# A sine-scored attention layer on one core: where three small products, a tanh and the first loads stand in the queues

## The chip, the core and the metric

The kernel runs on one core of one Trainium2 chip. PE (TensorE) multiplies matrices into PSUM, ACT (ScalarE) evaluates functions such as sine, sigmoid and tanh, DVE (VectorE) does elementwise work, POOL (GpSimd) some small steps, and SP (SyncE) issues the transfers. Each engine works off its own queue in order and waits on semaphores. The metric is device time in microseconds of one execution, median of three runs.

## The reference, cut to what matters

Sixteen rows (batch entries) of 512 tokens with 128 features go through a half-weighted feed-forward, an attention whose scores are sums of five sines, and a second half-weighted feed-forward:

```
x = x + 0.5 * ffn(layernorm(x))
x = x + attn(layernorm(x))
x = x + 0.5 * ffn(layernorm(x))

def attn(x):                      # 16 heads of 8 features
    q, k, v = (x @ W.T + b for each of q, k, v), split into heads
    sim = q k^T / sqrt(8) / (abs(temperature) + 0.1)
    scores = sum over 5 frequencies f of alpha[h, f] * sin(2 pi sim / f + phi[h, f])
    w = sigmoid(scores);  w = w / (sum(w) + 1e-10)
    out = (w @ v) @ Wo.T + bo
    return layernorm(out) * gamma + beta

def ffn(x):
    return tanh(x @ weight @ aux_weight1 @ aux_weight2 + bias)
```

For each row, 16 heads x 5 frequencies x 512 x 512 sines are evaluated; that is the bulk of the work.

## The kernel before

A row b is worked in two halves of eight heads (units 0 to 7 of `acc`). The argument of the sine, already reduced to turns, comes out of PE: for each head and frequency one product of a 64-partition key tile `kt` and a query tile `qt`. Both hold split parts (high and low) of the values, so that the product rounds away whole turns. An angle block is 128 keys x 512 queries, four blocks make one sine tile m, and a half has 40 sine tiles (`order()`: two heads of a pair take turns, frequency by frequency). An angle set s is two blocks in two PSUM banks; sine tile m is sets 2m and 2m+1, and a half has 80 sets. Three sets are in flight (six banks). Banks 6 and 7 (`BK_A`, `BK_B`) serve everything else.

ACT (`sines`, L927) turns each set into sines in the ring `sins`, which has six slots of one sine tile. DVE (`add_sines`, L1262) scales and adds the tiles of frequencies 1 to 4 into `acc`: 32 additions a half, as frequency 0 is taken in with frequency 1. ACT waits for `b_fma` before it overwrites a ring slot. After the 80 sets of a half ACT evaluates eight sigmoids (L934) in place in `acc`. PE then multiplies them with the values (`attend`, L665), and DVE copies the result (`copy_pv`, L1144) to `o_sb`.

Everything else of the layer stands between these. On PE, `beside_first_half` and `beside_second_half` put one small product behind each of a few angle sets: transposes of the normalised x (from set `X_T_FROM`) and of x1 (`X1_T_FROM`) and x2 (`X2_T_FROM`), the feed-forward products (`X_FF_FROM`, `X2_FF_FROM`), values, keys, queries, and the output projection. Each first waits for DVE's copy of its input. On DVE, `first_half(m)` and `second_half(m)` put the copies ahead of the addition of sine tile m. On ACT, the tanh of row b+2's first feed-forward (L946) and that of row b-1's last one (L940) stand between the sines and the sigmoids of a half. SP (`row` of the sync block) loads the head pairs two ahead, stores the images and moves results.

The order is written out by hand; a loop runs rows 1 to 13, and rows 0, 14 and 15 are straight code. Keys and queries of a row are split by DVE (`split`, L1087 to L1108) into `q_hi`, `q_lo`, `k_sp`, written by SP to an image in memory (`write_image`, L374 and L381) and read back pair by pair in the layout of `qt` and `kt` (`load_pair`, L399 and L403). Rows 0 and 1 (`first_...` functions) get their first feed-forward in the setup; their x1 tiles lie in `acc` units 7 and 6 and are stored by SP (L414). DVE waits for these stores (`f_stx`) at m = 10 of row 0, before it writes to those units.

## Time and profile before

| | |
|---|---|
| median of three runs | 3200.96 us (3200.16 to 3202.55) |
| the profiled execution | 3202.55 us, span 3200.8 us |
| ACT busy | 2994.3 us, 94% of the span |
| DVE busy | 2755.1 us, 86% |
| PE busy | 2314.6 us, 72% |
| DMA engines, mean busy share | 40.8% |
| granted TensorE clock, mean | 0.904 |

Busy time is the union of an engine's instructions. ACT overlaps the end of one call with the start of the next, so that a call lists 1311 ns and costs less. Idle time of an engine counts only where the engine that sets the pace waits for it.

### The profile page before, as it was taken

The page shows a single profiled execution, that of the slowest core. Times are in us where ns is not written, and L with a number is a line of the kernel's source. Part 1 is how long each engine was busy: PE and PEld are TensorE (multiplying, and loading weights), DVE is VectorE, ACT ScalarE, POOL GpSimd, SP SyncE. Part 2 cuts the span into 40 slices and gives each one's busy share as a digit, 9 for nine tenths or more (in the row PEclk, how much of TensorE's full clock was granted, in tenths as well). Part 3 has the DMA queues.
Part 4 walks back from the last instruction along what each step waited for, and adds up shares of the span by engine and source line. Part 5 has one row for each costly group of instructions (what it writes and reads, how often), then busy time and mean ns, then how long its engine had stood idle before and what let it go on. Part 6 is the DMA issues. An engine that isn't in the chain of part 4 may idle for free.

```text
span 3200.8 us, 33098 instructions
## 1 busy us (share of the span) xinstructions
PE 2314.6 (72%) x8193; PEld 1057.4 (33%) x8193; DVE 2755.1 (86%) x2413; ACT 2994.3 (94%) x2951; POOL 86.5 (3%) x77
## 2 busy tenths in 40 slices
PE   3777777777777877677877777777778776778774
PEld 2333333333333333233333334333333332333331
DVE  3998898988889989889888989889898898898785
ACT  1999999999999999999999999999999999999995
POOL 1000000000000000000000000000000000000000
PEclk7999998999898988999988989988989889899997
DMA  4443344433444434445333444344444344454320
GB/s 116 121 132 88 94 116 115 115 93 91 109 105 117 112 84 102 105 108 127 93 92 97 110 120 112 92 94 110 105 117 109 82 101 102 112 128 102 87 63 19
DMA packets 93014, 327.74 MB, mean 102 GB/s; under 512 B 23787, under 2 KB 24818, under 8 KB 70258
## 3 DMA queue, kind: packets, MB, share of 16 engines
q1 hardware_dynamic: 92914, 326.78, 40.8%
q14 instruction: 83, 0.68, 0.1%
q8 instruction: 17, 0.28, 0.0%
HBM read 219.23 MB, written 103.55 MB: 101 GB/s over the span
## 4 chain that ended last, share of the span: by engine, by line
ACT 43%; issue 35%; PE 11%; DVE 8%; SPq 1%; DMA 1%; ACTq 1%; DVEq 0%; POOL 0%; POOLq 0%
ACT sins L927 27%; ACT acc L934 12%; DVE acc L1262 7%; PE ps L657 6%; PE ps L665 4%; ACT L934 1%; PE ps L595 1%; ACTq L925 1%; ACT L940 1%; ACT L946 1%; PE ps L586 1%; DMA x_scratch<-acc 1%; SPq L381 0%; PE ps L590 0%; ACT hc L940 0%
## 5 line engine op out<-in xcount | busy, mean ns | idle before, releaser
L927 ACT ACTIVATE sins<-ps 128x1024 f32<-128x1024 f32 x2560 | 2363.0, 1311 | 98.5 <-PE ps L657 96.2
L657 PE MATMUL ps<-qt,kt 128*128 128x512 f32 x5120 | 1884.5, 458 | 425.7 <-ACT sins L927 334.7
L1262 DVE SCALAR_TENSOR_TENSOR acc<-acc,ratio,sins 128x2048 f32<-128x2048 f32 x768 | 1754.0, 2344 | 7.0 <-ACT sins L927 6.9
L657 PEld LDWEIGHTS ps<-qt,kt 128*128 128x128 f32 x5120 | 815.1, 196 | 1343.5 <-ACT sins L927 1190.5
L1262 DVE SCALAR_TENSOR_TENSOR acc<-sins,ratio 128x2048 f32<-128x2048 f32 x256 | 591.0, 2345 | 72.4 <-ACT sins L927 71.9
L665 PE MATMUL ps<-acc,v_s 128*32 128x512 f32 x2048 | 318.5, 741 | 323.7 <-ACT acc L934 322.4
L934 ACT ACTIVATE acc<-acc,alpha_s 128x2048 f32<-128x2048 f32 x256 | 488.0, 1989 | 0.4
L1144 DVE COPY o_sb<-ps 128x512 f32<-128x512 f32 x64 | 44.2, 691 | 255.2 <-ACT sins L927 153.4
L665 PEld LDWEIGHTS ps<-acc,v_s 128*32 128x32 f32 x2048 | 55.5, 120 | 576.7 <-ACT acc L934 451.5
L927 ACT ACT_TABLE_LOAD x32 | 41.1, 1283 | 43.0 <-PE ps L657 42.5
L586 PE MATMUL ps<-cst,hc 128*128 128x128 f32 x64 | 24.4, 391 | 68.1 <-DVE hTa L1176 58.4
L869 POOL TENSOR_TENSOR rs<-var,mhalf 128x8 f32<-128x8 f32 x17 | 27.8, 1636 | 1689.7 <-DVE var L993 1689.7
L590 PE MATMUL ps<-bias_r,ones_r 2*128 2x512 f32 x48 | 26.7, 557 | 43.5 <-DVE wa L1170 30.2
L1091 DVE SCALAR_TENSOR_TENSOR q_lo<-xq,s_f,q_hi 128x512 fp32r<-128x512 f32 x80 | 58.0, 741 | 0.0
L607 PEld LDWEIGHTS ps<-wvT,hT 128*128 128x128 f32 x256 | 48.7, 193 | 11.1
L867 POOL TENSOR_TENSOR rs_x<-var_x,mhalf 128x4 f32<-128x4 f32 x14 | 14.1, 1008 | 1327.4 <-DVE var_x L993 1327.4
L987 DVE TENSOR_SCALAR wa<-xa,mv_x,rs_x 128x128 f32<-128x128 f32 x56 | 15.5, 339 | 33.6 <-ACT sins L927 33.6
L607 PE MATMUL ps<-wvT,hT 128*128 128x64 f32 x256 | 42.8, 251 | 0.0
L934 ACT ACT_TABLE_LOAD x32 | 41.1, 1283 | 0.6
L601 PE MATMUL ps<-hTa,wqk 128*128 128x256 f32 x120 | 38.2, 400 | 4.4 <-DVE xk L1073 4.4
L940 ACT ACTIVATE hc<-ps 128x512 f32<-128x512 f32 x16 | 9.6, 597 | 33.7 <-PE ps L595 33.5
L1087 DVE TENSOR_SCALAR q_hi<-xq,s_f 128x512 fp32r<-128x512 f32 x80 | 39.2, 490 | 0.0
(124 smaller groups left out, 695.7 us busy)
## 6 DMA issues: line engine op xcount, KB each, us to landing
qt<-q_image SPq DMA_DIRECT2D x512, 320.0 KB, 5.9
q_image<-q_hi SPq DMA_DIRECT2D x64, 640.0 KB
kt<-k_image SPq DMA_DIRECT2D x256, 128.0 KB, 6.8
k_image<-k_sp SPq DMA_DIRECT2D x192, 128.0 KB
q_image<-q_lo SPq DMA_DIRECT2D x32, 640.0 KB
oT_scratch<-o_sb SPq DMA_DIRECT2D x256, 16.0 KB
hc<-oT_scratch SPq DMA_DIRECT2D x16, 256.0 KB, 2.7
xc<-x_scratch SPq DMA_DIRECT2D x16, 256.0 KB, 2.8
```

Source lines behind the costliest of these rows:

```text
L586: return nc.tensor.transpose(ps[:, bank, P * t:P * (t + 1)], src[:, t, :], ident)
L601: mm = nc.tensor.matmul(ps[:, bank, cols], wqk[:, n, :], src[:, cols], start=True, stop=True)
L607: mm = nc.tensor.matmul(ps[:, bank, VH * t:VH * (t + 1)], hT[:, P * t:P * (t + 1)], wvT[:, VH * half:VH * (half + 1)], start=True, stop=True)
L657: mm = nc.tensor.matmul(ps[:, (s % SETS) * BANKS_SET + i, :], kt[:, slot, a, P * kb:P * (kb + 1)], qt[:, slot, f, :], start=True, stop=True)
L665: mm = nc.tensor.matmul(ps[R * g:R * (g + 1), bank, :], v_s[:, t, q * G + g, :], acc[:, (q % QPH) * G + g, L * t:L * (t + 1)], start=(t == ...
L927: act.activation(ring[:, at:at + hi - lo, :], ps[:, bank:bank + hi - lo, :], ACT.Sin, scale=-TWO_PI_DOWN).then_inc(b_sin, 1)
L934: act.activation(acc[:, u, :], acc[:, u, :], ACT.Sigmoid, scale=alpha_s[:, h, NF - 1:NF]).then_inc(b_sig, 1)
L940: act.activation(hc[:, :, :], by_token(BK_B), ACT.Tanh).then_inc(c_th, 1)
L1087: nc.vector.tensor_scalar(q_hi[:, f, :], xq[:, :], s_f[:, f:f + 1], None, ALU.mult).then_inc(b_step, 1)
L1091: nc.vector.scalar_tensor_tensor(out=q_lo[:, f, :], in0=xq[:, :], scalar=s_f[:, f:f + 1], in1=q_hi[:, f, :].bitcast(F32), op0=ALU.mult, op ...
L1144: nc.vector.tensor_copy(o_sb[:, slot, :], ps[:, (BK_B, BK_A)[slot], :]).then_inc(b_o, 1)
L1262: ins = nc.vector.scalar_tensor_tensor(out=acc[:, unit, :], in0=before, scalar=ratio[:, h, f - 1:f], in1=sins[:, m % SINS, :], op0=ALU.mul ...
```

## The change

The kernel already has three sets of two angle banks. The change has these parts:

- ACT: the tanh of each half stands behind the first sigmoid instead of ahead of all eight.
- PE and DVE: most of the small products stand behind later angle sets, and the copies they need ahead of other additions. In a first half the copy of row b-1's last product and the normalisation stand at m = 1 (2 before) and the copy of x transposed at 7 (10). In a second half they are at 1 (2), 5 (8), 20 (18) and 27 (25).
- The start: pairs 0 and 1 of row 0 no longer come from the image. SP copies the constants and the queries, ACT the keys, from the split arrays into `qt` and `kt`, eight partitions at a time. Both image halves are written behind that, and then x1 is stored. The constant tile `q_const` is filled by ACT, not DVE. The second normalisation of row 1 stands behind the split of row 0, and its transposes behind the values.

```diff
+            def first_pair_constants(pair):
+
+                for a in range(2):
+                    h = 2 * pair + a
+                    for c in range(2):
+                        to = slice(P // 2 * a + R * c + 3 * HD, P // 2 * a + R * (c + 1))
+                        sp.dma_start(qt[to, pair, :, :].bitcast(F32).rearrange("r f l -> r (f l)"),
+                                     q_const[HD * h:HD * (h + 1), :, :].rearrange("r f l -> r (f l)")).then_inc(b_first[pair], 16)
+                        sp.dma_start(kt[to, pair, a, :].bitcast(F32), k_const[0:HD, c, :]).then_inc(b_first[pair], 16)
+
+            def first_pair_queries(pair):
+
+                for a in range(2):
+                    h = 2 * pair + a
+                    hi, lo = (t[HD * h:HD * (h + 1), :, :].bitcast(F32).rearrange("r f l -> r (f l)") for t in (q_hi, q_lo))
+                    for c in range(2):
+                        for at, src in ((0, hi), (1, lo), (2, hi)):
+                            to = P // 2 * a + R * c + HD * at
+                            sp.dma_start(qt[to:to + HD, pair, :, :].bitcast(F32).rearrange("r f l -> r (f l)"), src).then_inc(b_first[pair], 16)
+
+            sp.wait_ge(s_ones, 5)
+            first_pair_constants(0)
+            first_pair_constants(1)
+            sp.wait_ge(b_step, SPLIT_STEPS)
+            first_pair_queries(0)
+            first_pair_queries(1)
+            for slot in range(2):
+                sp.sem_inc(b_ld[slot], PAIR_DMAS * 16)
             write_image(0, 0)
+            write_image(0, 1)
             sp.wait_ge(b_cst, IMAGE_CONSTS * 16)
-            sp.wait_ge(s_ones, 5)
-            load_pair(0, 0)
-            load_pair(0, 1)
-            write_image(0, 1)
+            sp.wait_ge(b_img[0], IMAGE_DMAS * 16)
             for r in range(FIRST):
                 sp.wait_ge(f_xb[r], 1)
                 sp.dma_start(x1_d[r], px[r]).then_inc(f_stx[r], 16)
...
                     if at % PAIR_BLOCKS == 0:
+                        if isinstance(b, int) and b == 0 and pair < 2:
+                            pe.wait_ge(b_first[pair], FIRST_DMAS * 16)
                         pe.wait_ge(b_ld[slot], (b * PAIRS_HALF + pair // 2 + 1) * PAIR_DMAS * 16)
...
-            X_T_FROM, X_FF_FROM, V1_FROM, OUT_FROM = (set_of(m * BLOCKS) for m in (5, 13, 18, 29))
-            X1_T_FROM, X2_T_FROM, V0_FROM = (set_of(m * BLOCKS) for m in (4, 9, 13))
-            X2_FF_FROM, KEYS_FROM, QUERIES_FROM = (set_of(m * BLOCKS) for m in (17, 22, 28))
+            X_T_FROM, X_FF_FROM, V1_FROM, OUT_FROM = (set_of(m * BLOCKS) for m in (6, 15, 18, 33))
+            X1_T_FROM, X2_T_FROM, V0_FROM = (set_of(m * BLOCKS) for m in (4, 12, 16))
+            X2_FF_FROM, KEYS_FROM, QUERIES_FROM = (set_of(m * BLOCKS) for m in (20, 27, 35))
...
+            def first_pair_keys(pair):
+
+                act.wait_ge(s_ones, 5)
+                for a in range(2):
+                    h = 2 * pair + a
+                    for c in range(2):
+                        for at, n in ((0, 2 * c), (1, 2 * c), (2, 2 * c + 1)):
+                            to = P // 2 * a + R * c + HD * at
+                            act.dma_start(kt[to:to + HD, pair, a, :].bitcast(F32),
+                                          k_sp[HD * h:HD * (h + 1), n, :].bitcast(F32)).then_inc(b_first[pair], 16)
...
+            act.wait_ge(s_tables, 1)
+            act.activation(q_const, phi_s[:, :].rearrange("p (f o) -> p f o", o=1).to_broadcast([P, NF, L]), ACT.Copy).then_inc(s_staged, 1)
             first_copy(0, 2, 2, hT[:, :].rearrange("p (t d) -> p t d", t=TC))
+            act.wait_ge(b_step, SPLIT_STEPS)
+            first_pair_keys(0)
+            first_pair_keys(1)
             first_copy(1, 4, 2, hTa[:, :].rearrange("p (t d) -> p t d", t=TC))
+            act.wait_ge(b_cst, IMAGE_CONSTS * 16)
...
                 sines(b, 0)
+                sigmoids(b, 0, range(0, 1))
                 if further:
                     act.wait_ge(a_ff, b + 1)
                     act.activation(wa[:, :, :], by_token(BK_B), ACT.Tanh).then_inc(a_th, 1)
-                sigmoids(b, 0)
+                sigmoids(b, 0, range(1, UNITS))
                 sines(b, 1)
+                sigmoids(b, 1, range(0, 1))
                 if not first:
                     x2_tanh(b)
-                sigmoids(b, 1)
+                sigmoids(b, 1, range(1, UNITS))
...
+            dve.wait_ge(s_ones, 5)
+            nc.vector.tensor_copy(itemp[:, 0:1], itemp[:, 1:2]).then_inc(s_tables, 1)
             first_x1(0)
             first_stats(0, 1)
-            nc.vector.tensor_copy(q_const, phi_s[:, :].rearrange("p (f o) -> p f o", o=1).to_broadcast([P, NF, L])).then_inc(s_staged, 1)
-            first_normalise(0, 1)
-            first_x1(1)
-            first_stats(1, 1)
 
 
             al = alpha_bc[:, 0:H * NF].rearrange("p (h f) -> p h f", h=H)
             then_wait(nc.vector.tensor_scalar(a_neg, al, 0.0, None, ALU.is_lt))
             then_wait(nc.vector.tensor_scalar(a_neg, a_neg, -2.0, 1.0, ALU.mult, ALU.add))
-            first_normalise(1, 1)
+            first_normalise(0, 1)
             then_wait(nc.vector.tensor_tensor(a_abs, al, a_neg, ALU.mult))
-            dve.wait_ge(s_ones, 5)
-            nc.vector.tensor_copy(itemp[:, 0:1], itemp[:, 1:2]).then_inc(s_tables, 1)
+            first_x1(1)
+            first_stats(1, 1)
 
...
+            first_normalise(1, 1)
...
-                    if m == 2:
+                    if m == 1:
                         if not first:
                             copy_pv(b - 1, NQ - 1)
                         if further:
@@ -1278,14 +1326,14 @@
                         take_keys(1, BK_A)
                     if first and m == 11:
                         take_queries(1)
+                    if m == 7 and further:
+                        copy_x_transposed(b)
                     if m == 10:
                         if first:
                             for r in range(FIRST):
                                 dve.wait_ge(f_stx[r], 16)
                         else:
                             invert_denominators(b - 1)
-                        if further:
-                            copy_x_transposed(b)
                     if m == 22:
...
-                    if m == 2:
+                    if m == 1:
                         copy_pv(b, 1)
                         if not first:
                             normalise_x2(b)
-                    if m == 8 and further:
+                    if m == 5 and further:
                         copy_x1_transposed(b)
                     if m == 14 and not first:
                         copy_x2_transposed(b)
-                    if m == 18 and not last:
+                    if m == 20 and not last:
                         copy_values(b + 1, 0, BK_A)
-                    if m == 25 and further:
+                    if m == 27 and further:
                         take_keys(b + FIRST, BK_A)
```

How the instructions move, on ACT, around the end of the first half of row 0 (wa: x of row 2; acc: the scores of eight heads). Before:

```order
L927 ACTIVATE sins<-ps 128x1024 x80
L946 ACT_TABLE_LOAD
L946 ACTIVATE wa<-ps 128x512
L934 ACT_TABLE_LOAD
L934 ACTIVATE acc<-acc,alpha_s 128x2048 x8
L927 ACT_TABLE_LOAD
```

And now:

```order
L974 ACTIVATE sins<-ps 128x1024 x80
L981 ACT_TABLE_LOAD
L981 ACTIVATE acc<-acc,alpha_s 128x2048
L994 ACTIVATE wa<-ps 128x512
L981 ACTIVATE acc<-acc,alpha_s 128x2048 x7
L974 ACT_TABLE_LOAD
```

The tanh has moved behind one sigmoid, and one table load is no longer there.

On DVE, in the second half of row 0 (acc: additions; hTa: x1 transposed; v_s: values; xk: keys). Before:

```order
L1144 COPY o_sb<-ps 128x512 x2
L1262 SCALAR_TENSOR_TENSOR acc<-sins,ratio 128x2048 x2
L1262 SCALAR_TENSOR_TENSOR acc<-acc,ratio,sins 128x2048 x4
L1176 COPY hTa<-ps 128x512
L1262 SCALAR_TENSOR_TENSOR acc<-acc,ratio,sins 128x2048 x2
L1262 SCALAR_TENSOR_TENSOR acc<-sins,ratio 128x2048 x2
L1262 SCALAR_TENSOR_TENSOR acc<-acc,ratio,sins 128x2048 x4
L1125 TENSOR_TENSOR v_s<-ps,bv_bc 128x4x8x8
```

And now:

```order
L1192 COPY o_sb<-ps 128x512 x2
L1310 SCALAR_TENSOR_TENSOR acc<-sins,ratio 128x2048 x2
L1310 SCALAR_TENSOR_TENSOR acc<-acc,ratio,sins 128x2048
L1224 COPY hTa<-ps 128x512
L1310 SCALAR_TENSOR_TENSOR acc<-acc,ratio,sins 128x2048 x5
L1310 SCALAR_TENSOR_TENSOR acc<-sins,ratio 128x2048 x2
L1310 SCALAR_TENSOR_TENSOR acc<-acc,ratio,sins 128x2048 x6
L1172 TENSOR_TENSOR v_s<-ps,bv_bc 128x4x8x8
```

The copy of hTa stands behind three additions instead of six, and the values behind two more.

On SP, behind the constants' stores of the setup (8x8x2560: eight heads, eight rows; 32x2560: a quarter of a pair's queries). Before:

```order
L374 DMA q_image<-q_hi 8x8x2560
L374 DMA q_image<-q_lo 8x8x2560
L374 DMA q_image<-q_hi 8x8x2560
L381 DMA k_image<-k_sp 8x8x512 x6
L399 DMA qt<-q_image 32x2560 x4
L403 DMA kt<-k_image 64x512 x2
```

And now, with rows of the same kinds left out where the dots stand:

```order
L414 DMA qt<-sins 8x2560
L416 DMA kt<-sins 8x512
...
L426 DMA qt<-q_hi 8x2560
L426 DMA qt<-q_lo 8x2560
...
L376 DMA q_image<-q_hi 8x8x2560
...
L442 DMA x_scratch<-acc 128x512 x2
L401 DMA qt<-q_image 32x2560 x4
```

Sixteen copies of constants and 24 of queries, of eight partitions each, now stand ahead of the two image halves; the first load from the image is that of pair 2.

## Rows read from the trace of the kernel before

**Rows 1.** The page's and the list's costliest groups: count | busy us, mean ns | idle before.
```profile
L927 ACT ACTIVATE sins<-ps 128x1024 f32<-128x1024 f32 x2560 | 2363.0, 1311 | 98.5 <-PE ps L657 96.2
L1262 DVE SCALAR_TENSOR_TENSOR acc<-acc,ratio,sins 128x2048 f32<-128x2048 f32 x768 | 1754.0, 2344 | 7.0 <-ACT sins L927 6.9
...
L940 ACT ACT_TABLE_LOAD x15 | 19.2, 1283 | 0.3
...
L946 ACT ACT_TABLE_LOAD x14 | 18.0, 1283 | 0.3
```

**Rows 2.** ACT in order of time, row 3: start us, us, what [idle before].
```profile
681.63 1.94 ACT L927 ACTIVATE sins<-ps 128x1024 f32<-128x1024 f32 x2 [1.79 <-PE ps L657]
...
731.06 1.28 ACT L946 ACT_TABLE_LOAD   x1
732.35 0.60 ACT L946 ACTIVATE wa<-ps 128x512 f32<-128x512 f32 x1
732.97 1.28 ACT L934 ACT_TABLE_LOAD   x1
...
772.57 56.17 ACT L927 ACTIVATE sins<-ps 128x1024 f32<-128x1024 f32 x61 [3.90 <-PE ps L657]
```

**Rows 3.** Who waited for whom: us in total, times, longest us.
```profile
PE ps L586 <- DVE hTa L1176: 58.4, 13, 4.5
...
PE ps L590 <- DVE wa L1170: 30.2, 13, 2.3
```

**Rows 4.** The start: SP and ACT in order of time; the chain, start us, us.
```profile
43.05 0.63 SPq L374 DMA_DIRECT2D q_image<-q_hi  x1
...
76.24 15.69 ACT L927 ACTIVATE sins<-ps 128x1024 f32<-128x1024 f32 x17
...
93.85 1.02 ACT L927 ACTIVATE sins<-ps 128x1024 f32<-128x1024 f32 x1 [1.92 <-PE ps L657]
...
81.98 16.23 DMA x_scratch<-acc
```

**Rows 5.** ACT in order of time: x tanh of rows 0 and 13, row 14, the last tanh.
```profile
153.60 0.60 ACT L946 ACTIVATE wa<-ps 128x512 f32<-128x512 f32 x1
...
2677.89 0.60 ACT L946 ACTIVATE wa<-ps 128x512 f32<-128x512 f32 x1
...
2797.14 70.69 ACT L927 ACTIVATE sins<-ps 128x1024 f32<-128x1024 f32 x77 [0.22 <-PE ps L657]
...
2888.86 70.69 ACT L927 ACTIVATE sins<-ps 128x1024 f32<-128x1024 f32 x77 [0.31 <-PE ps L657]
...
3196.92 0.60 ACT L940 ACTIVATE hc<-ps 128x512 f32<-128x512 f32 x1 [33.51 <-PE ps L595]
```

**Rows 6.** DVE and ACT in order of time, row 0.
```profile
102.87 4.61 DVE L1262 SCALAR_TENSOR_TENSOR acc<-sins,ratio 128x2048 f32<-128x2048 f32 x2 [0.89 <-ACT sins L927]
...
175.25 70.69 ACT L927 ACTIVATE sins<-ps 128x1024 f32<-128x1024 f32 x77 [0.32 <-PE ps L657]
...
252.14 0.74 DVE L1078 TENSOR_SCALAR xq<-ps,bqk 128x512 f32<-128x512 f32 x1
```

**Rows 7.** DVE and PE in order of time, second half of row 3.
```profile
770.38 0.68 DVE L1176 COPY hTa<-ps 128x512 f32<-128x512 f32 x1
...
771.21 0.45 PE L586 MATMUL ps<-cst,hc 128*128 128x128 f32 x1 [4.49 <-DVE hTa L1176]
```

**Rows 8.** Stretches: length, PE, PEld, DVE, ACT, POOL busy, PEclk, DMA share, GB/s.
```profile
26.00:36.00 10.00, 6.38 (x21) 5.27 (x22) 5.31 (x22) 1.19 (x2) 3.49 (x3) 1.00 0.71 184
44.00:64.00 20.00, 0.00 (x0) 0.00 (x0) 2.00 (x11) 0.00 (x0) 1.02 (x1) 0.50 0.44 138
52.00:56.00 4.00, 0.00 (x0) 0.00 (x0) 0.00 (x0) 0.00 (x0) 0.00 (x0) 0.50 0.50 189
66.00:72.00 6.00, 0.00 (x0) 0.00 (x0) 0.00 (x0) 0.00 (x0) 0.00 (x0) 0.50 0.99 215
...
178.50:179.00 0.50, 0.50 (x3) 0.14 (x1) 0.50 (x1) 0.50 (x2) 0.00 (x0) 1.00 0.32 53
```

More of the change, by code:

```diff
@@ L227, in build @@
         b_ld = [sem(f"b_pair_loaded_{slot}") for slot in range(2)]
+        b_first = [sem(f"b_first_row_pair_loaded_{slot}") for slot in range(2)]
         b_t = sem("b_angles_ready")
@@ L295, in build @@
         PAIR_DMAS = 6
+        FIRST_DMAS = 32
         LAST = B - 1
@@ L633, in _ @@
             first_transposes(0, 2, 2)
-            first_transposes(1, 4, 2)
             pe.wait_ge(f_c[0], 2)
@@ L642, in _ @@
                 values(V_FIRST, 0, t)
+            first_transposes(1, 4, 2)
             def angle_set(b, half, s):
@@ L928, in sines, with sigmoids @@
                                    ACT.Sin, scale=-TWO_PI_DOWN).then_inc(b_sin, 1)
-            def sigmoids(b, half):
-                for u in range(UNITS):
+            def sigmoids(b, half, units):
+                for u in units:
                     h = half * UNITS + u
```

## The prediction

> **What bounds the kernel now.** I began with the page's busy times and costliest groups. ACT is the fullest engine. Its 2560 sine calls are busy for 2363.0 us, 0.923 us each, and DVE's additions cost 1754.0/768 = 2.28 us each [rows 1]. I then read ACT in order of time. A half of a row is 80 sine calls, a tanh, eight sigmoids and the table loads between them. From half to half ACT stops only inside the sines: for 1.8 us in the first half shown and 3.9 us in the second. Every stop ends on PE [rows 2], and the sines' waits for it come to 96.2 us [rows 1]. The list of waits shows whom PE waits for at those places: 58.4 us for DVE's copy of hTa, 30.2 us for DVE's copy of wa [rows 3]. So ACT sets the pace, and DVE reaches it through PE's queue, where a small product that waits for a copy stands ahead of the next angle sets. DVE is nearly as full as ACT while sines run, so the second question was how close it is behind. The third was the start: the first sine runs at 76.24 [rows 4].
>
> **The loads.** In before, tanh loads a table (1.28) and the first sigmoid behind it another (1.28) [rows 2]. There are 15 loads at the x2 tanh and 14 at the x tanh [rows 1]. The very last tanh, which follows sigmoids, runs without a load [rows 5], so the sigmoid's table serves it. The changed order of ACT has a load at the sigmoid and none at the tanh. 29 loads go, 29 x 1.283 = 37.2 us, all on ACT. One is in row 0, which is worked out apart: 28 x 1.283 = 35.9. What the tanh now comes later (by one sigmoid, less a load: 0.6 us) is hidden: DVE takes it only behind its last additions, which end about 6 us after the last sine [rows 6].
>
> **The merged products.** In a second half hTa is copied at 770.38, before addition 8. PE's transposes of x2, which stand behind set 18, start at 771.21 after 4.5 us of waiting, and ACT loses 3.9 us [rows 2, 7]. Now the copy stands before addition 5, three additions (6.8 us) earlier, and the transposes behind set 24, six sets (6 x 0.92 = 5.5 us) later. That is over 12 us of room against 4.5 us. In a first half the copy of wa moves from position 10 to 7 and its product from set 26 to 30, about 7 + 3.7 us against 2.3 us. The others (values, keys, queries, output product) move behind sets where their inputs are ready, with DVE's copies moved two positions with them. So the stops go: of 96.2 us, 31 starts of a half keep 0.22 to 0.31 us each [rows 5], about 8.0, and row 0, worked out apart, had 2.4 (the 1.92 shown [rows 4] and 0.5 behind it); 85.8 us are left to gain. That halves run without a stop when no product waits is seen in rows 14 and 15: 77 sines in 70.69 us, and from one such start to the next 2888.86 - 2797.14 = 91.7 us [rows 5].
>
> **What could be late next.** DVE. In row 0's second half ACT already ran without a stop, 77 sines from 175.25. DVE's additions ended at 252.14, 6.2 us behind the last sine (245.94) [rows 6]. It may be some 6 to 8 us behind before ACT lacks a ring slot (sine m needs slot m-6 freed; six sines are 11 us, less the addition under way). A steady half has one or two of DVE's short calls more than this one, which leaves an estimated margin of 1 to 2 us. The copy of o_sb now waits for one sine less and hides better. I take 0 us of loss, and keep 0 to 1.5 us for each of 26 halves as bounds.
>
> **The start.** Here lies the doubtful part. Before: both halves of the image go to memory, pairs 0 and 1 come back, and x1 is stored behind that; it lands at 98.2 [rows 4], just when DVE needs it for its position 10. Now 64 small copies of eight partitions each fill pairs 0 and 1 (16 of constants, 24 of queries, and 24 of keys on ACT's queue), and both image halves and x1 are queued behind them. Their bytes: constants 8 x 80 + 8 x 16 = 768 KB; each pair 12 x 80 + 12 x 16 = 1152 KB. What rate? Three kinds of transfer stand in the trace [rows 8]. An image write (eight heads, 64 partitions) moved 189 GB/s at its best with 0.50 of the 16 engines' time, 23.6 GB/s for each busy engine. Pair loads (32 partitions a copy) moved 215 GB/s with 0.99, 13.6 for each. The only copies of eight partitions, the heads' stores, moved 53 GB/s with 0.32, 10.4 for each. The fewer partitions a copy spans for its engines, the slower each busy engine is, so something behind them is shared. The upper bound is 189 GB/s, the lower 53. I take 53, the row of the same shape, although SP's issue rate may also have held it down there.
>
> The Trainium skill's page SBUF — State Buffer, section "Door 1: The DMA port swizzle", says that four neighbouring partitions share one of 16 ports, and that a transfer's rate is its ports times 27.2 GB/s; eight partitions are then two ports, 54.4 GB/s by that page. The Trainium skill's page DMA: Bandwidth & Descriptors, section "Why a DMA increments its semaphore by 16 and not by 1", says that a copy runs on the largest number of engines, up to 16, that divides its slowest dimension, and on the lowest-numbered ones: eight here, the same eight as the image writes. The traces agree as far as they go (a share of 0.50 in the image write), and by these two rules the new copies queue in front of the images rather than beside them; the sum would be the one below.
>
> The constants' stores keep the DMA busy until 36 [rows 8]. Then at 53 GB/s: constants 14.5, to 50.5; pair 0 21.7, to 72.2, by when the queries have long been issued (the split ended at 43 before [rows 4] and ends some 5 us earlier now). With keys of pair 1 in between and the landing, PE starts near 75, and behind its first set and the table load (1.28) the first sine comes at 77.5 against 76.24: no gain. Pair 1 is there at 93.9, just in time for set 20. The image halves at 0.44 x 20 x 2 = 17.6 us of eight engines each: 129.1. The stores of x1: 131. DVE stands at position 10 until then. Its additions from position 12 start at 131.8 against 102.87 [rows 6], +28.9, and it is full from there. ACT may run six slots ahead and meets the ring at sine 27. That needs addition 23, the tenth from there: 131.8 + 10 x 2.28 + 0.3 (values) = 154.9. With 2 x 0.923 = 1.85 us a sine tile it ends its sines at 154.9 + 13 x 1.85 = 179.0. Before, its tanh began at 153.60 [rows 5] behind a load, so the sines ended at 152.3: +26.6, less the load: row 0 ends 25.3 us later. Pair 2, behind x1, lands at 134 and is needed at about 133: inside this.
>
> **The sum.** The profiled execution took 3202.55 us (span 3200.8). 3202.55 - 35.9 - 85.8 + 25.3 = 3106.2. A second way: rows 1 to 13 took (2677.89 - 153.60)/13 = 194.2 us each [rows 5]; two halves of 91.7 and a tanh of 0.6 make 184.6. 3202.55 - 13 x 9.6 - 2 x 1.3 (the loads in rows 14 and 15) + 25.3 = 3100.5; it also counts the short gaps behind a stop. I take the middle, 3103.4, and since the profiled run was 1.6 us above the median, **3102 us**.
>
> **Rivals.** (1) The small copies run at the image write's 189 GB/s. For: the heads' stores were small enough to be held by their issue alone. Against: 10.4 GB/s for a busy engine in them. Then constants end at 40, pair 0 at 46, pair 1 at 52, the images at 87.5 and x1 at 89.5; ACT's own 24 issues, at up to SP's 0.6 us each [rows 4], hold the first sine until about 52. Additions from position 12 start at 90.3, 12.6 us earlier than before, and row 0 ends 14 us earlier: 3102 - 39 = 3063. (2) DVE becomes the bound: the ring stops ACT in every steady half. For: the margin of 1 to 2 us. Against: row 0's second half. Price 1 to 2 us x 26: 3128 to 3154. (3) The products wait at their new places: the stops stay, only the loads go: 3102 + 86 = 3188. Against: over 10 us of room. (4) Slower than before: the eight-partition copies crawl. They run from SBUF to SBUF, while the heads' stores went to memory, and no row shows the one for eight partitions. Place: between 36 and 94 of the start; 3.07 MB at 53 GB/s are 58 us. The forecast lies 99 us below before, so it turns where the copies take 157 us, 20 GB/s; at 15 GB/s they take 205 us, and the kernel 3102 + 147 = 3249. Against: the heads' stores, of the same shape, ran at 2.6 times the rate at which it turns.
>
> **How the numbers follow.** Forecast 0.60, (1) 0.13, (2) 0.19, (3) 0.05, (4) 0.03. The forecast's own spread is 15 us each way. The range for 8 in 10 goes down to 3068, between the forecast and (1), and up to 3138, inside (2). About 0.2% is what a measurement of this kernel tells from none. Faster 0.96 (all but (4)), same 0.01, slower 0.03.
>
> **What would show it.** 29 fewer table loads, none at a tanh; ACT's waits for PE in the sines near 10 us outside row 0; tanh to tanh 184.6 us a row; DMA at about half share and 50 GB/s from 36 to 94; first sine near 77; DVE idle before its position 10 until about 131; the second half of row 0 starting near 197. The prediction is wrong if the first sine comes at 52, if ACT waits for DVE's additions in steady rows, or if a wait of PE for copies comes back at sets 24 or 30.

## The result, and the profile after

The changed kernel takes **3076.05 us** (median of 4 runs, 3074.88 to 3077.86) against 3201.76 us of the kernel before beside it. The ratio is 0.9608, with a 95% interval from 0.9592 to 0.9625. 3102 was predicted, with a range of 3068 to 3138: the sign and the range hold, and the change gives 26 us more than the forecast. Its profiled execution took 3074.88 us (span 3073.1), so against the forecast's own sum for a profiled execution (3106.2) 31.3 us are to be explained. The first views are the page's busy times and costliest groups of the changed kernel (count | busy us, mean ns | idle before, and its releaser):

```profile
PE 2293.7 (75%) x8193; PEld 1015.9 (33%) x8193; DVE 2748.3 (89%) x2412; ACT 2946.9 (96%) x2923; POOL 86.6 (3%) x77
...
L974 ACT ACTIVATE sins<-ps 128x1024 f32<-128x1024 f32 x2560 | 2353.9, 1423 | 17.2 <-PE ps L687 8.4
...
L974 ACT ACT_TABLE_LOAD x32 | 41.1, 1283 | 9.6 <-PE ps L687 9.1
...
L981 ACT ACT_TABLE_LOAD x32 | 41.1, 1283 | 0.6
```

Against [rows 1], the sines' idle time fell from 98.5 to 17.2 us, 8.4 of it from PE (96.2 before), and both groups of table loads at the tanh calls are gone; loads stand only at the sines and the sigmoids, 32 each. The sines themselves are busy for 9.1 us less (2363.0 to 2353.9).

A steady row of ACT in order of time (start us, us, what, idle before) shows what is left of the half's end:

```profile
645.49 70.69 ACT L974 ACTIVATE sins<-ps 128x1024 f32<-128x1024 f32 x77 [0.22 <-PE ps L687]
716.19 1.28 ACT L981 ACT_TABLE_LOAD   x1
717.49 2.00 ACT L981 ACTIVATE acc<-acc,alpha_s 128x2048 f32<-128x2048 f32 x1
719.40 0.58 ACT L994 ACTIVATE wa<-ps 128x512 f32<-128x512 f32 x1
719.88 13.34 ACT L981 ACTIVATE acc<-acc,alpha_s 128x2048 f32<-128x2048 f32 x7
733.24 1.28 ACT L974 ACT_TABLE_LOAD   x1
```

77 sines run in 70.69 us without a stop, where [rows 2] had stops of 1.8 and 3.9 us. From the sines' end to the next load for sines it is 733.24 - 716.19 = 17.05 us. The tanh starts 0.09 us before the sigmoid ahead of it has ended (717.49 + 2.00 = 719.49, against 719.40), and the sigmoids start 0.10 us before the tanh has ended; between functions with a load between them [rows 2] there was no such overlap.

The start is the other place. ACT and SP of the changed kernel in order of time; L940 is the keys' small copies, L414 the constants', L426 the queries', L376 and L383 the image:

```profile
37.88 31.48 ACTq L940 DMA_DIRECT2D kt<-k_sp  x24
...
80.36 15.69 ACT L974 ACTIVATE sins<-ps 128x1024 f32<-128x1024 f32 x17
97.11 13.90 ACT L974 ACTIVATE sins<-ps 128x1024 f32<-128x1024 f32 x15 [1.06 <-PE ps L687]
118.92 1.94 ACT L974 ACTIVATE sins<-ps 128x1024 f32<-128x1024 f32 x2 [7.91 <-DVE acc L1310]
...
182.06 2.85 ACT L974 ACTIVATE sins<-ps 128x1024 f32<-128x1024 f32 x3
```

```profile
28.36 2.43 SPq L414 DMA_DIRECT2D qt<-sins  x1
...
43.96 1.03 SPq L426 DMA_DIRECT2D qt<-q_hi  x1
...
75.98 1.60 SPq L426 DMA_DIRECT2D qt<-q_hi  x1
77.86 1.39 SPq L376 DMA_DIRECT2D q_image<-q_hi  x1
...
110.06 3.11 SPq L442 DMA_DIRECT2D x_scratch<-acc  x2
```

PE and DVE there, in order of time:

```profile
77.79 2.90 PE L687 MATMUL ps<-qt,kt 128*128 128x512 f32 x6 [37.73 <-SPq L435]
...
115.87 0.75 DVE L1125 TENSOR_SCALAR xq<-ps,bqk 128x512 f32<-128x512 f32 x1 [10.36 <-DMA x_scratch<-acc]
```

SP's queue reads as a chain: its 24 query issues last until 77.6, the semaphore increment behind them (L435) lets PE go at 77.79, the first sine runs at 80.36 (76.24 before [rows 4]). The image halves are issued behind that, from 77.86 to about 110, then x1 at 110.06, and DVE stands 10.36 us for x1 at its position 10. ACT runs out of ring slots and stops 7.91 us. The second half of row 0 starts at 182.06, against 172.08 before: row 0 is 10.0 us longer, not 25.3.

The rate in the two stretches of the start (us, busy us of each engine, PE clock, DMA share, GB/s):

```profile
48.00:80.00 32.00, 2.21 (x5) 1.82 (x6) 0.00 (x0) 1.53 (x2) 0.00 (x0) 0.50 0.48 62
80.00:112.00 32.00, 25.73 (x87) 13.20 (x85) 20.56 (x14) 29.93 (x33) 0.00 (x0) 0.98 0.50 171
```

The same half of the 16 engines' time moves 62 GB/s in the copies of eight partitions and 171 GB/s in the image writes. The list of queues for the first stretch (packets, MB, share of the 16 engines) tells SP's copies (q1) from ACT's (q10):

```profile
q1 hardware_dynamic: 339, 1.73, 45.5%
q10 hardware_dynamic: 256, 0.26, 2.4%
```

In 32 us that is 54 GB/s for SP's queries and 8 for ACT's keys.

### The profile page after: what moved, and what is told of

It reads as the page before. It is cut to its first block, busy times and chain, and to the rows that moved or that the text cites. A ratio compares the mean times of both kernels' runs of the same rounds, so it can differ in the third digit from the quotient of the medians.

```text
span 3073.1 us, 33119 instructions
## 1 busy us (share of the span) xinstructions
PE 2293.7 (75%) x8193; PEld 1015.9 (33%) x8193; DVE 2748.3 (89%) x2412; ACT 2946.9 (96%) x2923; POOL 86.6 (3%) x77
## 4 chain that ended last, share of the span: by engine, by line
ACT 51%; issue 29%; DVE 9%; PE 7%; SPq 3%; ACTq 1%; DMA 0%; DVEq 0%; POOL 0%; POOLq 0%
ACT sins L974 37%; ACT acc L981 12%; DVE acc L1310 8%; PE ps L695 4%; PE ps L687 2%; ACT L981 1%; SPq L426 1%; ACTq L972 1%; SPq L383 1%; SPq L376 0%; ACT hc L987 0%; SPq L414 0%; PE ps L623 0%; ACT wa L994 0%; DVE hTa L1224 0%
## 5 line engine op out<-in xcount | busy, mean ns | idle before, releaser
L974 ACT ACTIVATE sins<-ps 128x1024 f32<-128x1024 f32 x2560 | 2353.9, 1423 | 17.2 <-PE ps L687 8.4
L687 PEld LDWEIGHTS ps<-qt,kt 128*128 128x128 f32 x5120 | 784.3, 191 | 1404.0 <-ACT sins L974 1273.6
L1036 DVE TENSOR_SCALAR wa<-xa,mv,rs 128x128 f32<-128x128 f32 x56 | 15.6, 343 | 24.5 <-POOL rs L899 24.5
```

Source lines behind the costliest of these rows:

```text
L687: mm = nc.tensor.matmul(ps[:, (s % SETS) * BANKS_SET + i, :], kt[:, slot, a, P * kb:P * (kb + 1)], qt[:, slot, f, :], start=True, stop=True)
L974: act.activation(ring[:, at:at + hi - lo, :], ps[:, bank:bank + hi - lo, :], ACT.Sin, scale=-TWO_PI_DOWN).then_inc(b_sin, 1)
L1036: last = nc.vector.tensor_scalar(dst[:, t, :], src[:, t, :], mv[:, t, 0:1], rs[:, t:t + 1], ALU.subtract, ALU.mult)
```

## The experiments

Theory T, as the traces gave it: the gain is the sum of loads, stops and the overlaps that come with both, and the new start costs time because x1 stands behind 64 slow copies and both image halves. The rivals were that the parts interact (one pays only with the other), that the first sine rather than x1 sets row 0, that the copies are held by their count rather than by bytes, and that DVE has no room left. The times of before beside the runs were 3201.28, 3201.34 and 3201.54 us.

### The parts alone

**e1_tanh**, the kernel before with the tanh moved:

```diff
-                sigmoids(b, 1)
+                sigmoids(b, 1, range(0, 1))
...
+                sigmoids(b, 1, range(1, UNITS))
```

> The kernel before with only the tanh moved behind the first sigmoid. Theory (the table loads lie wholly on ACT, which sets the pace): 29 loads of 1.283 us go, and each tanh overlaps a sigmoid where it stood alone behind a load, some 0.15 us more each: 37 to 42 us less than before, about 3162 us; ACT's waits for PE inside the sines stay near 96 us. Rival (the loads were partly hidden and the change as a whole earned its gain elsewhere): under 25 us less.

Measured 3156.35 us, ratio 0.9861 [0.9844, 0.9877]: -44.9 us, a little more than the 37 to 42 expected. The group of its sines:

```profile
L927 ACT ACTIVATE sins<-ps 128x1024 f32<-128x1024 f32 x2560 | 2362.9, 1309 | 94.6 <-PE ps L657 92.4 <-DVE acc L1264 0.3
```

29 loads are 37.2 us and the stops got 96.2 - 92.4 = 3.8 shorter. The rest is the overlap. Before, the sines ended where the tanh's load of [rows 2] begins (731.06), and the load for the next sines came here:

```profile
749.53 1.28 ACT L927 ACT_TABLE_LOAD   x1
```

That is 18.47 us; less a load of 1.28 it is 17.19, against 17.05 now, about 0.14 us each and 29 x 0.14 = 4.1. Together 45.1.

**e2_products**, the kernel before with the products and DVE's copies at their new places:

```diff
-            X_T_FROM, X_FF_FROM, V1_FROM, OUT_FROM = (set_of(m * BLOCKS) for m in (5, 13, 18, 29))
+            X_T_FROM, X_FF_FROM, V1_FROM, OUT_FROM = (set_of(m * BLOCKS) for m in (6, 15, 18, 33))
...
-                    if m == 8 and further:
+                    if m == 5 and further:
                         copy_x1_transposed(b)
...
```

> The kernel before with only the places of the small products on PE and of DVE's copies changed. Theory: all stops of ACT inside the sines of rows 1 to 13 go, 86 us of waits, and with them some 9 to 12 us of sine calls that did not overlap their neighbours behind a stop: 95 to 100 us less, about 3104 us. Rival (what the trace shows as waits is the whole of it): 86 us less, 3115 us. Rival (the products wait at their new places): under 50 us less.

Measured 3103.04 us, ratio 0.9695 [0.9679, 0.9711]: -98.2 us.

```profile
L927 ACT ACTIVATE sins<-ps 128x1024 f32<-128x1024 f32 x2560 | 2353.6, 1430 | 8.8 <-PE ps L657 8.5
```

The idle time fell by 98.5 - 8.8 = 89.7 us, and the sines' busy time by 9.4, since a run of calls without a stop overlaps (17 of them in 15.69 us, 0.923 each) and one that stands alone behind a stop takes 1.02 [rows 4]. Together 99.1. The named waits fell from 86 to 32; at 0.1 us each that is 5.4 of the 9.4 us, and where the other 4.0 come from isn't shown.

**e3_start**, the kernel before with the new start alone:

```diff
-            write_image(0, 0)
-            load_pair(0, 0)
-            load_pair(0, 1)
+            first_pair_constants(0)
+            first_pair_constants(1)
+            sp.wait_ge(b_step, SPLIT_STEPS)
+            first_pair_queries(0)
+            first_pair_queries(1)
...
+            write_image(0, 0)
             write_image(0, 1)
...
```

> The kernel before with only the new start: pairs 0 and 1 filled by 64 copies of eight partitions, the images and the x1 stores behind them. Theory (the start delays row 0: first sine 4 us later, then DVE waits some 10 us for x1): 10 to 12 us more than before, about 3212 us. Rival (the start gains because its parts lie earlier, and the loss seen in the changed kernel comes from the moved products of row 0): no change or faster.

Measured 3218.86 us, ratio 1.0057 [1.004, 1.0074]: +17.6 us, and more than the 10 to 12 expected. ACT in order of time, then DVE:

```profile
98.23 9.31 ACT L974 ACTIVATE sins<-ps 128x1024 f32<-128x1024 f32 x10 [0.43 <-PE ps L687]
119.45 1.02 ACT L974 ACTIVATE sins<-ps 128x1024 f32<-128x1024 f32 x1 [11.92 <-PE ps L687]
...
188.84 2.85 ACT L974 ACTIVATE sins<-ps 128x1024 f32<-128x1024 f32 x3
```

```profile
116.30 0.69 DVE L1216 COPY wa<-ps 128x512 f32<-128x512 f32 x1 [10.28 <-DMA x_scratch<-acc]
```

At the old places DVE's copy of wa stands behind the wait for x1, and PE's product with wa ahead of the next angle sets: ACT stops 11.92 us for PE at 107.5, where the changed kernel stops 7.91 us for the ring at 111.0. The new place of the copy (position 7, ahead of that wait) takes some of the new start's price away.

**e4_old_start**, the tanh and the products on the old start (the two edits above together):

```diff
+                sigmoids(b, 1, range(1, UNITS))
...
+                    if m == 5 and further:
```

> The tanh and the product places together, on the old start. Theory (the three parts add up): the changed kernel less its start's cost, 3076 - 11 = 3065 us. Rival (the new start is needed for the gain, or the two other parts overlap in what they earn): 3076 us or more.

Measured 3062.19 us, ratio 0.9567 [0.9551, 0.9583]. The whole change is 13.9 us slower than these two parts: its start is a loss. Here the second half of row 0 starts at 168.87, 13.2 us ahead of 182.06:

```profile
75.86 6.52 ACT L927 ACTIVATE sins<-ps 128x1024 f32<-128x1024 f32 x7
...
168.87 2.86 ACT L927 ACTIVATE sins<-ps 128x1024 f32<-128x1024 f32 x3
```

The three parts alone add to -44.9 - 98.2 + 17.6 = -125.5, and the change gave -125.7. The two gains overlap by 4.0 us (143.1 apart, 139.1 together; the waits for PE fell by 3.8 us in e1 and by 87.7 in e2, but in e4 only by 88.1, to 8.1), and the start costs 3.7 us less at the new places (13.9 against 17.6): the two interactions cancel by chance.

### What in the start costs the time

**e5_credit** takes the first sine ahead and leaves x1 where it is:

```diff
+            for slot in range(2):
+                sp.sem_inc(b_ld[slot], PAIR_DMAS * 16)
             sp.wait_ge(b_step, SPLIT_STEPS)
             first_pair_queries(0)
             first_pair_queries(1)
-            for slot in range(2):
-                sp.sem_inc(b_ld[slot], PAIR_DMAS * 16)
...
             first_pair_keys(0)
+            first_copy(1, 4, 2, hTa[:, :].rearrange("p (t d) -> p t d", t=TC))
             first_pair_keys(1)
-            first_copy(1, 4, 2, hTa[:, :].rearrange("p (t d) -> p t d", t=TC))
```

> The changed kernel with the count that lets PE read pairs 0 and 1 raised ahead of the query copies' issue, not behind it, and with the copy of hTa between ACT's two groups of key copies. Theory (row 0 is bound by the landing of x1's stores behind both image halves; the first sine's time counts for nothing): first sine near 71 instead of 80, DVE waits some 20 us for x1 instead of 10, the total stays at 3076 within 1.5 us. Rival (the late first sine is what the start costs): the total falls by about 9 us, to 3067.

Measured 3074.43 us (3073.49 to 3075.93), 1.6 us below the changed kernel's median and within the two spreads. ACT in order of time, then PE and DVE:

```profile
71.39 15.69 ACT L974 ACTIVATE sins<-ps 128x1024 f32<-128x1024 f32 x17
...
119.25 1.94 ACT L974 ACTIVATE sins<-ps 128x1024 f32<-128x1024 f32 x2 [15.69 <-DVE acc L1310]
...
182.24 2.86 ACT L974 ACTIVATE sins<-ps 128x1024 f32<-128x1024 f32 x3
```

```profile
68.82 2.90 PE L687 MATMUL ps<-qt,kt 128*128 128x512 f32 x6 [28.99 <-ACTq L961]
...
116.21 0.75 DVE L1125 TENSOR_SCALAR xq<-ps,bqk 128x512 f32<-128x512 f32 x1 [19.68 <-DMA x_scratch<-acc]
```

The first sine comes 9.0 us earlier, DVE's wait for x1 grows from 10.36 to 19.68, and the second half starts at 182.24 as before. What releases the first sine is not what sets row 0; x1 is. The PE line tells one thing more: the data of pair 0 was in place by 68.82 at the latest, while the changed kernel's PE started at 77.79. Even here it wasn't the data that PE waited for last, but an increment on ACT (L961) that stands behind the issue of pair 1's keys.

**e6_x1_first** moves x1 ahead of the images, and the second image half behind the load of pair 2:

```diff
-            write_image(0, 0)
-            write_image(0, 1)
...
             for r in range(FIRST):
                 sp.wait_ge(f_xb[r], 1)
                 sp.dma_start(x1_d[r], px[r]).then_inc(f_stx[r], 16)
+            write_image(0, 0)
...
                 next_pair(i, 0)
+                if first:
+                    write_image(0, 1)
```

> The changed kernel with x1's stores ahead of the image halves, and the second image half behind the load of pair 2. Theory (the place of x1's stores in SP's queue is what stops DVE in row 0): first sine at 80 as before, x1 lands near 83, no wait of DVE at position 10, pair 2 lands near 106 and is needed near 115, so row 0 runs without a stop and the total falls by 7 to 8 us, to about 3068. Rival (the volume of transfers bounds row 0, whatever their order): PE then waits for pair 2, and the total stays at 3074 or more.

Measured 3066.61 us, ratio 0.9581. DVE no longer waits for x1, and ACT's stop at the ring is gone:

```profile
80.95 6.52 ACT L975 ACTIVATE sins<-ps 128x1024 f32<-128x1024 f32 x7
...
97.71 57.89 ACT L975 ACTIVATE sins<-ps 128x1024 f32<-128x1024 f32 x63 [0.64 <-PE ps L688]
...
173.96 2.85 ACT L975 ACTIVATE sins<-ps 128x1024 f32<-128x1024 f32 x3
```

173.96 against e4's 168.87 is the later first sine alone (80.95 against 75.86, 5.1 us each). So the start's 13.2 us in row 0 are 8.1 us of x1 (with the order of the image halves) and then 5.1 us of first sine. The first sine counts only once x1 is out of the way: in e5 it gave nothing. The whole time fell by 9.4 us; the 1.3 us beyond row 0's 8.1 aren't placed.

**e7_half_copies** asks what sets the pace of the small copies, bytes or count:

```diff
-                            sp.dma_start(qt[to:to + HD, pair, :, :].bitcast(F32).rearrange("r f l -> r (f l)"), src).then_inc(b_first[pair], 16)
+                            for part in range(2):
+                                cols = slice(part * NF * L // 2, (part + 1) * NF * L // 2)
+                                sp.dma_start(qt[to:to + HD, pair, :, :].bitcast(F32).rearrange("r f l -> r (f l)")[:, cols],
+                                             src[:, cols]).then_inc(b_first[pair], 16)
...
```

> The changed kernel with each of SyncE's 24 small query copies cut into two of half the columns: the same bytes, 48 copies instead of 24. Theory (the copies are held by the bytes that their few engines and ports move; SyncE issues at 1.5 us a copy only because the transfers behind it are that slow): 0.75 us an issue, the last query issue still near 77 us, first sine near 80, time 3076 as before the cut (3073 to 3080). Rival (each copy has a fixed cost of its own on the issuing engine, some 1.2 to 1.5 us): 24 more issues add 25 to 35 us to SyncE's row, first sine near 110, x1 lands near 145 and the time is near 3100.

Measured 3077.25 us, ratio 0.9612 [0.9596, 0.9628], which is the changed kernel's time. SP in order of time:

```profile
43.95 1.80 SPq L428 DMA_DIRECT2D qt<-q_hi  x2
...
78.50 1.34 SPq L428 DMA_DIRECT2D qt<-q_hi  x2
```

48 issues end at 79.84, where 24 ended at 77.58: 0.75 us an issue in place of 1.4. Both theories' numbers are far apart here, and it is the bytes. SP is slow in issuing because the transfers that it has issued are slow.

**e8_early_split** goes back to the loads from the image, and keeps the rest of the new setup, in which the split ends some 5 us earlier:

```diff
-            first_pair_constants(0)
...
-            first_pair_queries(1)
             write_image(0, 0)
+            sp.wait_ge(b_cst, IMAGE_CONSTS * 16)
+            load_pair(0, 0)
+            load_pair(0, 1)
             write_image(0, 1)
```

> The changed kernel with pairs 0 and 1 loaded from the image as before, but with the rest of the new setup (the constants made by ACT, row 1's second normalisation behind the split). Theory (the split ends 5 us earlier and the loads follow it): first sine near 71, the total 5 us below that of the old start with the new places (3062), so about 3057. Rival (the loads wait for something else, such as the constants' stores): 3062.

Measured **3057.14 us** (3056.5 to 3058.06), ratio 0.9549 [0.9533, 0.9565]: 18.9 us below the changed kernel, and the fastest of all.

```profile
70.89 15.69 ACT L943 ACTIVATE sins<-ps 128x1024 f32<-128x1024 f32 x17
...
165.48 2.86 ACT L943 ACTIVATE sins<-ps 128x1024 f32<-128x1024 f32 x3
```

```profile
95.95 0.74 DVE L1094 TENSOR_SCALAR xq<-ps,bqk 128x512 f32<-128x512 f32 x1
```

The way through memory that the change avoids gives a first sine at 70.89; the direct copies gave 80.36 in the changed kernel and 71.39 in e5, where PE didn't wait for the last query's issue. So on the first sine alone the two ways are level. What the way through memory gains lies behind it: DVE is past its position 10 at 95.95 without a wait for x1, and in e5 at 116.21. No run has e5's early increment and e6's early x1 together, so how near the direct copies can come with both is not shown.

**e9_pair0** tries a mixture, pair 0 by small copies and pair 1 from the image, with x1's stores ahead of pair 1's load and the second image half behind that of pair 2:

```diff
             first_pair_queries(0)
-            first_pair_queries(1)
             write_image(0, 0)
...
+            load_pair(0, 1)
...
```

> The changed kernel with pair 0 alone filled by small copies (32), then the first image half, x1's stores, pair 1 from the image, and the second image half behind the load of pair 2. Theory (small copies of 1.54 us each are worth their place for pair 0 alone): pair 0 is there near 57 and the first sine near 60, PE waits some 8 us for pair 1, no wait of DVE for x1; total about 3053. Rival (the first image half, held up by the small copies, makes pair 1 so late that nothing is won over loading from the image): 3057 or more.

Measured 3057.94 us (ratio 0.9552), no better than e8. 3053 was expected; the expectation's rival, 3057 or more, is what came.

```profile
66.56 15.99 ACT L972 ACTIVATE sins<-ps 128x1024 f32<-128x1024 f32 x17
...
91.01 55.11 ACT L972 ACTIVATE sins<-ps 128x1024 f32<-128x1024 f32 x60 [4.00 <-PE ps L686]
```

Half of the copies bring the first sine to 66.56, not to 60, and what is won there goes again in a stop of 4.00 us for pair 1, whose load stands behind the write of the image's first half.

### How much room DVE has

**e10_eight_more** and **e11_sixteen_more** put short calls into each half of the changed kernel, whose result nothing reads:

```diff
+                    if m == 12:
+                        for k in range(8):
+                            nc.vector.bn_stats(out=pad[:, k, :], in_=bv_bc[:, :])
```

> The changed kernel with eight short DVE calls (bn_stats over 128x128 into a tile that nothing reads) more in each half at position 12, some 0.15 to 0.25 us each, 1.2 to 2 us a half. Theory (DVE ends 6.8 us behind the last sine and has 1 to 2 us of room in a half before ACT lacks a ring slot): little is lost, 0 to 0.7 us for each of 32 halves, time 3076 to 3098. Rival A (the room is larger than 4 us, because DVE catches up in the 17 us between the sines of two halves): 3076 to 3078, and still so with sixteen calls. Rival B (no room, DVE already sets the pace): the full 1.2 to 2 us a half is lost, 3115 to 3140.

> The same with sixteen such calls in each half, 2.4 to 4 us a half. Theory (1 to 2 us of room): 1.0 to 2.5 us lost in each of 32 halves, time 3108 to 3156, with waits of ACT for DVE's additions in every half. Rival A (room over 4 us): 3076 to 3080 and no such waits. Rival B (no room): 2.4 to 4 us a half, 3153 to 3204.

Measured 3093.15 us (ratio 0.9659 [0.9643, 0.9675]) and 3141.0 us (0.981 [0.9794, 0.9827]). With eight calls, DVE in order of time and the list of waits (us in total, times, longest):

```profile
488.30 1.58 DVE L1321 BATCH_NORM_STATS2 pad<-bv_bc 128x6 f32<-128x128 f32 x8
```

```profile
ACT sins L975 <- DVE acc L1311: 17.1, 28, 9.2
```

The same two views with sixteen:

```profile
493.57 3.13 DVE L1321 BATCH_NORM_STATS2 pad<-bv_bc 128x6 f32<-128x128 f32 x16
```

```profile
ACT sins L975 <- DVE acc L1311: 57.3, 117, 9.9
```

1.58 us more work in each of 32 halves cost (3093.15 - 3076.05)/32 = 0.53 us a half, 3.13 us cost (3141.0 - 3076.05)/32 = 2.03. The first leaves a room of 1.05 us, the second of 1.10. The last 1.55 us of work cost 1.50. So DVE is about 1.1 us a half short of being the bound, and beyond that every microsecond counts in full. The listed waits aren't the loss itself: 8.2 us of them stand in row 0 of the changed kernel too, so that eight calls added 8.9 us of waits for DVE to a loss of 17.1; another 6.9 us is sines that take longer behind the stops (busy for 2360.8 us against 2353.9).

## Why the prediction was right in its main course, and where its terms were off

**The bound and the loads: right, the size a little short.** 29 loads are gone and none stands at a tanh. The term of 35.9 us did not have the overlap of tanh and sigmoid, some 3.9 us (28 x 0.14).

**The stops: right, the size short.** After the start of row 0 the halves run as the forecast's rows 14 and 15 did [rows 5], and the waits for PE fell to 8.4 us. The term of 85.8 left out that sines behind a stop take longer: their busy time fell by 9.1 us, and the small gaps beside the named waits from 98.5 - 96.2 = 2.3 to 17.2 - 8.4 - 8.2 = 0.6. The second way of the sum had counted all this in rows 1 to 13: from the x tanh of row 0 to that of row 13 [rows 5] it forecast 184.6 us a row (two halves, each of 91.7 and a tanh of 0.6), and (2561.96 - 166.93)/13 = 184.2 were measured:

```profile
166.93 0.58 ACT L994 ACTIVATE wa<-ps 128x512 f32<-128x512 f32 x1
...
2561.96 0.57 ACT L994 ACTIVATE wa<-ps 128x512 f32<-128x512 f32 x1
```

For what lies behind that tanh it took off two loads only. Before, the second half of row 0 began here:

```profile
172.08 2.86 ACT L927 ACTIVATE sins<-ps 128x1024 f32<-128x1024 f32 x3
```

From there to the end of the span the changed kernel is (3200.8 - 172.08) - (3073.1 - 182.06) = 137.7 us shorter, and the sum had 121.7. Of the 16.0 us between, 3.9 (overlap), 9.1 (busy sines) and 1.7 (gaps) are read; 1.3 are not placed.

**The start: the step that failed is the term of +25.3 us; it was +10.0.** DVE stands at position 10 for x1 and ACT runs into the ring, as forecast, but x1 came much sooner. DVE's additions behind position 10 start at 116.54, forecast 131.8, 15.3 us earlier, and this is the whole difference between +25.3 and +10.0: the forecast's own chain from there, 116.54 + 10 x 2.28 + 0.3 + 13 x 1.85 = 163.7, ends the sines where ACT's load at 163.72 shows that they ended. With the 16.0 us above, these 15.3 make the 31.3.

Three terms made nearly all of the 15.3, counted by SP's issues. The small copies gave way to the image at 77.86 and not at 93.9 (16.0 us). The image halves took 16.1 us each, and not 17.6 (3.0 us). Against that, x1 took 5.8 us from its first issue at 110.06 until DVE went on at 115.87, where 1.9 were allowed (3.9 us the other way). That is 15.1. For the copies, the constants were issued from 28.36 on, while the sum let them start at 36, and 62 GB/s were moved instead of 53. (The sum also took its KB, of 1024 bytes, for thousands; put right, its copies would have ended 1.4 us later still.)

**The first sine: its time was near, the reason was not.** 77.5 was forecast from the arrival of pair 0's data, and 80.36 was measured. But PE waited for SP's increment behind the last issue (L435), a link that the chain didn't have, and e5 shows pair 0 in place by 68.82 or before. That the two times nearly met is luck. It cost nothing here, since e5 took the link out and the time stayed.

The 53 GB/s were the highest half microsecond of a short burst of stores (41 and 45 GB/s in those beside it), so that they came near the rate of a 32 us stream is in part luck too. SP's query copies ran at 54 GB/s, and ACT's key copies added 8 beside them. The Trainium skill's page SBUF — State Buffer, section "Door 1: The DMA port swizzle", gives two ports for eight partitions, by which one such copy has an estimated 54.4 GB/s; SP's queue in the trace agrees, at 54 GB/s.

What didn't carry over is the rate for each busy engine, taken as 10.4 GB/s: it was 62/(16 x 0.48) = 8.1 over both queues, where the image writes had 171/(16 x 0.50) = 21.4. Nor is it a matter of the shape alone: SP's copies had 54/(16 x 0.455) = 7.4 for a busy engine, ACT's, of eight partitions too and a fifth of the bytes, 8/(16 x 0.024), about 21. No run changes the number of partitions with all else the same.

**The rivals.** (1), copies at 189 GB/s, fell: 62 were measured, and its early first sine (52) didn't come. It would have put the time near 3063, and e8 shows that a start without the small copies is worth 3057. (2), DVE as the bound, didn't come about, but was near: the estimate of 1 to 2 us of room is measured as 1.1, and DVE's additions end 6.8 us behind the last sine (forecast about 6). Together that puts the limit at 7.9 us, which the forecast had at 6 to 8. ACT and DVE at the end of a half:

```profile
439.81 1.28 ACT L981 ACT_TABLE_LOAD   x1
...
446.58 0.75 DVE L1125 TENSOR_SCALAR xq<-ps,bqk 128x512 f32<-128x512 f32 x1
```

And the ring stopped no steady half. ACT's waits for DVE in the sines:

```profile
ACT sins L974 <- DVE acc L1310: 8.2, 2, 7.9
```

Both are in row 0, the longer 7.9 us. (3), the products waiting at new places, fell in e2: 8.5 us of waits are left of 96.2. (4), slower than before by crawling copies, needed 20 GB/s. 62 were measured. The start by itself did make the kernel slower, by 17.6 us (e3), but not for that reason.

So of -125.7 us, the tanh and the products bring -139.1 and the start takes 13.9 back. The 13.9 are counted against the same kernel with the old start (e4), the 10.0 of the forecast's term against before, whose row 0 still had the load and the stops: e4's second half of row 0 starts 172.08 - 168.87 = 3.2 us sooner than before's.

## What to carry to other kernels

Direct copies that span few partitions need not beat a round trip through memory whose transfers span many: here the first sine came at 71.39 at best with both pairs copied directly (e5) and at 70.89 through memory (e8), and the direct copies held the queue at 54 GB/s where the image writes moved 171. Take the rate from a row of the same shape, look for the increment that really releases the consumer, and follow what stands behind the copies in the same queue, because the last of that (here x1) and not the first consumer set the time. When an engine is stopped often by short waits, count also what its calls lose behind each stop, here a tenth of the waits themselves. Before moving work onto an engine at 89%, measure its room with a few idle calls: here it was 1.1 us in 92.

## What the runs showed of the hardware that was not expected

- An engine that issues small copies is held by them: ACT was in its 24 key issues for 31.48 us, a median of 1.2 us each, SP at 1.4 us for each of the queries, where an image write of eight times the bytes, with nothing in flight ahead of it, took 0.63 us to issue [rows 4]. Halving each copy halved the time of its issue (e7), so what holds the engine are the bytes ahead of it, not a cost of the issue.
- 0.48 of the engines' time moved 62 GB/s and 0.50 moved 171 GB/s: the DMA share alone doesn't tell the rate reached.
- Sigmoid and tanh, with no load between them, overlap by about 0.1 us on ACT at each border (the tanh starts at 719.40, the sigmoid ahead of it ends at 719.49); with a load between them they don't.
